# A graph layer's scatter: six gather buffers instead of four, and row numbers for the scatter computed on ScalarE

**Profiler page.** How to read it: one execution, slowest core, us unless ns; L and a number is a source line. 1 busy time by engine, 2 the same in 40 slices (tenths; PEclk the granted TensorE clock), 3 DMA queues, 4 the chain that set the end, 5 groups by cost and what they waited for, 6 DMA issues and landing times.

```text
span 1192.3 us, 18930 instructions
## 1 busy us (share of the span) xinstructions
PE 1040.8 (87%) x7080; PEld 673.5 (56%) x7080; DVE 1060.6 (89%) x1681; ACT 581.3 (49%) x1287; POOL 681.1 (57%) x447
## 2 busy tenths in 40 slices
PE   5888888888876999999999999899999999999993
PEld 5877777777762445555455555455555444555541
DVE  7999999999954999988989899999999998999990
ACT  6777777677752344434444344444443444444340
POOL 3344334434435067666676666766666666776754
PEclk9999999999995899999999999999999999999997
DMA  8888888888873466666676666666666666666642
GB/s 260 275 286 288 280 281 293 283 277 285 297 286 117 159 198 186 180 164 191 199 202 182 171 163 197 203 199 186 184 182 181 190 202 202 194 182 175 173 96 28
DMA packets 75254, 246.78 MB, mean 207 GB/s; under 512 B 11038, under 2 KB 40574, under 8 KB 68892
## 3 DMA queue, kind: packets, MB, share of 16 engines
q1 hardware_dynamic: 37436, 213.28, 50.7%
q0 software_dynamic: 37728, 32.30, 17.2%
HBM read 165.32 MB, written 80.22 MB: 206 GB/s over the span
## 4 chain that ended last, share of the span: by engine, by line
DMA 29%; DVE 28%; POOL 28%; issue 10%; PE 4%; ACT 0%; POOLq 0%; SPq 0%; DVEq 0%; ACTq 0%
DMA out<-msg,row_i 27%; POOL out L619 20%; DVE r L525 8%; POOL xg L613 7%; DVE bst L512 7%; DVE prod L543 6%; DVE mv L516 2%; DMA out<-prod 2%; DVE prod L592 1%; PE psum L242 1%; DMA prod<-x 1%; DVE r L527 1%; DVE rstd L529 1%; DVE nbias L531 1%; PE psum L271 1%
## 5 line engine op out<-in xcount | busy, mean ns | idle before, releaser
L619 POOL DMA_INDIRECT out<-msg,row_i x196 | 331.5, 1691 | 227.9 <-DMA out<-msg,row_i 145.7
L592 DVE TENSOR_TENSOR prod<-psum,attr 128x2048 f32<-128x2048 f32 x147 | 332.0, 2286 | 42.9 <-PE psum L271 25.0
L308 PE MATMUL psum<-prod,w_sb 128*32 128x512 f32 x1176 | 264.0, 598 | 1.7 <-DVE prod L600 1.7
L628 POOL TENSOR_TENSOR prod<-prod,bu_all 128x1280 f32<-128x1280 f32 x49 | 142.4, 2907 | 200.7 <-DVE prod L543 196.3
L242 PE MATMUL psum<-prod 128*128 128x160 f32 x1568 | 234.6, 303 | 18.0 <-DVE prod L543 18.0
L613 POOL DMA_INDIRECT xg<-h_rows,dst_all x196 | 205.6, 1049 | 76.4 <-issue 59.4
L242 PEld LDWEIGHTS psum<-prod 128*128 128x128 f32 x1568 | 217.7, 191 | 27.9 <-ACT prod L398 27.2
L391 ACT ACTIVATE prod<-prod,nbias,rstd 128x160 f32<-128x160 f32 x392 | 171.3, 507 | 87.0 <-DVE nbias L531 87.0
L308 PEld LDWEIGHTS psum<-prod,w_sb 128*32 128x32 f32 x1176 | 64.6, 110 | 187.2 <-issue 158.9
L600 DVE TENSOR_TENSOR prod<-psum,attr 128x3072 f32<-128x3072 f32 x49 | 164.1, 3349 | 0.0
L586 DVE TENSOR_TENSOR prod<-psum,attr 128x2048 f32<-128x2048 f32 x49 | 111.9, 2283 | 25.7 <-PE psum L271 13.2
(11 more groups left out here) (63 smaller groups left out, 1594.1 us busy)
## 6 DMA issues: line engine op xcount, KB each, us to landing
attr<-attr_t SPq DMA_DIRECT2D x49, 2048.0 KB
prod<-x SPq DMA_DIRECT2D x48, 640.0 KB, 4.9
h_rows<-prod SPq DMA_DIRECT2D x48, 640.0 KB, 6.0
out<-prod SPq DMA_DIRECT2D x48, 640.0 KB, 4.5
src_row<-src_rows SPq DMA_DIRECT2D x49, 256.0 KB, 6.7
xg<-h_rows,dst_all POOLq DMA_INDIRECT x196
out<-msg,row_i POOLq DMA_INDIRECT x196
prod<-wu_top_blocks SPq DMA_DIRECT2D x1, 640.0 KB, 6.9
```

What stands on the lines that cost most here:

```text
L308: nc.tensor.matmul(bank[4][32 * h:32 * h + 32, :], w[:, 32 * h:32 * h + 32], p, start=(m == 0), stop=(m == 5))
L592: nc.vector.tensor_tensor(p_v[s][:, i], bank[far + i % 2].unsqueeze(1).unsqueeze(1).broadcast_to([P, 2, 2, CHUNK]), attr[:, s, 0:2 + i:1 + ...
L619: nc.gpsimd.indirect_dma_start(out=out, out_offset=bass.IndirectOffsetOnAxis(ap=row_i[:, k % 2, t:t + 1], axis=0), in_=msg[:, k % 2, t, 0: ...
L628: nc.gpsimd.tensor_tensor(xb[:, g % 2], x_sb[:, g % XS], bu_all[:].unsqueeze(1).broadcast_to([P, RPP, D]), ALU.add).then_inc(xb_ready, 1)
```

**Starting point.**

| what | value |
|---|---|
| time, median of 3 | 1197.65 us (1196.62 to 1205.97) |
| the profiled execution, time | 1194.12 us |
| the profiled execution, span | 1192.3 us |
| VectorE busy | 1060.6 us (89%) |
| TensorE busy | 1040.8 us (87%) |
| GpSimd busy | 681.1 us (57%) |
| ScalarE busy | 581.3 us (49%) |
| chain that ended last, by engine | DMA 29%, VectorE 28%, GpSimd 28%, issue 10%, TensorE 4% |
| TensorE busy, 400 to 600 us | 187.42 of 200 us |
| VectorE busy, 400 to 600 us | 185.77 of 200 us |

**Computes.**

```python
edge_index = jnp.stack([src, dst])
h = jnp.maximum(_layernorm(x), 0.0)
row, col = edge_index
tp = fctp_messages(h[col], edge_attr_32, W1, W2, W3, W4)
messages = tp @ Wm + bm
agg = jax.ops.segment_sum(messages, row, num_segments=N_NODES)
upd = jnp.concatenate([h, agg], axis=-1) @ Wu + bu
out = x + h + upd
```

**Modification.**

`NXG`, the number of buffers of gathered rows, goes from 4 to 6, so GpSimd issues 24 gathers before the first scatter and each later gather is for the chunk six further on. `rows` moves from VectorE, where it ran two chunks later between two products, to ScalarE, right behind the copies of the same chunk's messages. There it is two ReLU activations with a semaphore wait between them (the first makes 0 of a found marker, the second turns 0 into 1 and anything large into 0) and four activations of one column each that form the row number. The marker constants change with it, and VectorE sets one more constant at the start.

```diff
--- before.py
+++ after.py
@@ -27,7 +27,7 @@
 SPARE = 2 * P
 OUT_ROWS = N_NODES + SPARE
 W = D + 2
-NXG = 4
+NXG = 6
 STEPS = 7
 
 
@@ -109,7 +109,8 @@
         tp_a, tp_b = sb("tp_a", [P, CHUNK]), sb("tp_b", [P, CHUNK])
         raw_msg = sb("raw_msg", [P, TPC, W])
         msg = sb("msg", [P, 2, TPC, W])
-        shift = sb("shift", [P, 2, TPC])
+        later, again = sb("later", [P, 2, TPC]), sb("again", [P, 2, TPC])
+        after = sb("after", [P, 1])
         row_i = sb("row_i", [P, 2, TPC], i32)
 
 
@@ -467,6 +468,23 @@
             nc.scalar.activation(wc_a[:], bank[6][:, 0:D], ACT.Copy).then_inc(w_ready, 1)
             nc.scalar.activation(wc_b[0:1], bank[7][0:1, 0:D], ACT.Copy).then_inc(w_ready, 1)
             nc.scalar.activation(wc_b[MUL0:P], bank[7][MUL0:P, 0:D], ACT.Copy).then_inc(w_ready, 1)
+            def rows(k):
+                s = k % 2
+                act.wait_ge(msg_ready, 2 * k + 2)
+                found = msg[:, s].rearrange("p (h t) w -> p h (t w)", t=2)[:, :, D:2 * W:W + 1]
+                nc.scalar.activation(later[:, s].rearrange("p (h t) -> p h t", t=2), found, ACT.Relu,
+                                     scale=place[:, 4:5], bias=after[:]).then_inc(row_step, 1)
+                act.wait_ge(row_step, 2 * k + 1)
+                nc.scalar.activation(again[:, s], later[:, s], ACT.Relu, scale=-10.0, bias=one[:]).then_inc(row_step, 1)
+                act.wait_ge(row_step, 2 * k + 2)
+                if k >= 2:
+                    act.wait_ge(added, 16 * (2 + TPC * (k - 1)))
+                for t in range(TPC):
+                    at = TPC * k + t
+                    last = nc.scalar.activation(row_i[:, s, t:t + 1], again[:, s, t:t + 1], ACT.Identity,
+                                                scale=to_spare[:, at // 2, at % 2:at % 2 + 1], bias=src_f[:, at:at + 1])
+                last.then_inc(row_ready, 1)
+
             act.wait_ge(place_ready, 1)
             gathered_out(0)
             for k in range(NC + 1):
@@ -484,12 +502,14 @@
                     raw_out(k - 1, 1)
                     msg_out(k - 1, 0)
                     msg_out(k - 1, 1)
+                    rows(k - 1)
 
 
         @block.vector
         def _(dve):
             nc.vector.memset(eps_ap[:], EPS)
             nc.vector.memset(one[:], 1.0)
+            nc.vector.memset(after[:], 2.54)
             nc.vector.memset(tp_b[0:MUL0, :], 1.0)
             nc.vector.memset(wc_b[0:MUL0, :], 0.0)
             nc.vector.memset(zero_rows[:], 0.0).then_inc(prep, 1)
@@ -563,19 +583,9 @@
             nc.vector.tensor_copy(raw_msg[:, :, D:W], place[:, 0:4].rearrange("p (t c) -> p t c", t=2).unsqueeze(1)
                                   .broadcast_to([P, 2, 2, 2])).then_inc(place_ready, 1)
 
-            def rows(k):
-                s = k % 2
-                dve.wait_ge(msg_ready, 2 * k + 2)
-                found = msg[:, s].rearrange("p (h t) w -> p h (t w)", t=2)[:, :, D:2 * W:W + 1]
-                nc.vector.scalar_tensor_tensor(shift[:, s].rearrange("p (h t) -> p h t", t=2), found, place[:, 4:5],
-                                               to_spare[:, 2 * k:2 * k + 2], ALU.is_gt, ALU.mult).then_inc(row_step, 1)
-                dve.wait_ge(row_step, k + 1)
-                nc.vector.tensor_tensor(row_i[:, s], shift[:, s], src_f[:, TPC * k:TPC * k + TPC],
-                                        ALU.add).then_inc(row_ready, 1)
-
             dve.wait_ge(y_out[0], arrivals(NG - 1, 2))
             dve.wait_ge(y_out[1], 16 * (NG // 2))
-            for k in range(NC + 2):
+            for k in range(NC):
                 s = k % 2
                 if k < NC:
                     near, far = halves(k)
@@ -591,16 +601,12 @@
                         dve.wait_ge(v_fill, 2 * k + 1 + i // 2)
                         nc.vector.tensor_tensor(p_v[s][:, i], bank[far + i % 2].unsqueeze(1).unsqueeze(1).broadcast_to([P, 2, 2, CHUNK]),
                                                 attr[:, s, 0:2 + i:1 + i], ALU.mult).then_inc(product, 1)
-                        if i == 1 and k >= 2:
-                            rows(k - 2)
                         if i >= 1:
                             dve.wait_ge(product, STEPS * k + 1 + 2 * i)
                             nc.vector.tensor_tensor(p_v[s][:, 0, 1], p_v[s][:, 0, 1], p_v[s][:, i, 1], ALU.add).then_inc(product, 1)
                     dve.wait_ge(y_fill, k + 1)
                     nc.vector.tensor_tensor(p_y[s], psum[:, near:near + 2].unsqueeze(2).broadcast_to([P, 2, 3, CHUNK]),
                                             attr[:, s, 1:4].rearrange("p k u e -> p u k e"), ALU.mult).then_inc(product, 1)
-                elif k >= 2:
-                    rows(k - 2)
 
 
         @block.gpsimd
@@ -677,7 +683,7 @@
     spot = _np.arange(P)
     spread = (spot[:, None] % MUL1 == spot[None, :] // 4).astype(_np.float32)
     late = spread * (spot[:, None] >= 96)
-    own = (2.0 ** (60 - _np.arange(P, dtype=_np.float64))).reshape(P, 1)
+    own = (1.75 ** (64 - _np.arange(P, dtype=_np.float64))).reshape(P, 1)
     arrays = {
         "x": get("x")[:, hid],
         "dst_cols": dst.reshape(NC * TPC, P).T,
@@ -695,7 +701,7 @@
         "wu_bot": wu_low, "bu": get("L0_gnn_bu").reshape(D)[hid], "eye": eye[:P, :P],
         "delta": _np.repeat(eye[:MUL1, :MUL1], 4, axis=0),
         "select": _np.stack([spread, late], axis=1),
-        "places": _np.concatenate([own, 0 * own + 2.0 ** 70, 0 * own, own, 2.5 * own, own], axis=1).astype(_np.float32),
+        "places": _np.concatenate([own, 0 * own + 4 * own[0], 0 * own, own, -1 / own, own], axis=1).astype(_np.float32),
         "spare": (N_NODES + _np.arange(P, dtype=_np.float32).reshape(P, 1) + _np.array([[0, P]], _np.float32)),
     }
     nc = _bacc.Bacc("TRN2", target_bir_lowering=False, num_devices=1)
```

**Outcome.** The edit saved 2.8% of the run time.

The changed kernel took 1164.7 us (median of 4 runs, 1160.71 to 1174.2) against 1200.97 us of the kernel before (median of 4, 1196.62 to 1205.97): a ratio of 0.9718, with a 95% interval of 0.9671 to 0.9766. The profiled execution was the longest of its four, 1174.2 us, with a span of 1172.4 us. The mean granted clock was 0.962 to 0.967 in the four runs and 0.968 in the profiled run before, so the gain does not come from the clock. Where the runs of a kernel lie far apart, medians over all its runs stand beside the ratio, since the ratio and its interval take only the runs near the kernel's quickest.

A forecast was written before the change was run, and what follows sets the result against it. The prediction took GpSimd's serial scatter chain to bound the edge phase. Savings of 8 + 2 + 4 = 14 us took 1197.65 to about 1183 us, and calmer DMA perhaps 2 more: 1181 us, range 1158 to 1200.

The forecast's parts named there:

- The sign and the range: Whole kernel: 1181 us forecast, 1158 to 1200, with chance 0.60 of faster by over 1%.
- the sum of 14 us: Whole kernel: 8 us from moved gathers, 2 from the late wait, 4 from the earlier scatter start, off 1197.65 us.
- The scatter chain sets the pace, 16.15 us a chunk, and the buffers leave it as it is: Edge phase: GpSimd's serial scatters, waiting 145.7 us for landings, set the pace; two more buffers leave its work per chunk unchanged.
- Row numbers on ScalarE: the chain starts 4 us earlier: Before the first scatter: row numbers right behind the messages start the scatter chain some 4 us earlier than 415.44.
- Six small activations take some 3 us: ScalarE, behind chunk 0's messages: the six row-number activations with their waits may take 3 us.
- TensorE's wait for gathered rows brings nothing by itself, and the message buffers will hold TensorE instead: Edge phase: no gain from TensorE's 51.6 us wait; it runs ahead, then message buffers needing the scatter two chunks back hold it.
- Eight gathers moved to the idle time save 8 us, the late wait 2 more: Gathers moved into GpSimd's 31.23 us idle: two more chunks at 12.15 instead of 16.15 us, plus 2 us of late wait.
- A slightly calmer DMA may add 2 us: DMA traffic: slightly calmer transfers may save 2 us more, from about 1183 to 1181 us.
- VectorE's two operations are off the path: VectorE, each chunk: it loses two tiny operations that lie off the path, with no saving counted.
- The way to slower: Edge phase: shifted attribute load meets both pairs, half of 43 chunks lose 1.5 us, 1215 us; slower by over 1%: 0.11.

**Why the prediction was right in sign and half in size.**

**The main cause.** Most of the gain comes from when a chunk's row numbers are there, not from the engine that works them out, and it needs no more than four gather buffers. With the row numbers on VectorE as before and four gather buffers, but computed one or two products sooner, the median was 1167.47 us against 1195.88, 0.976 of it (ratio of the runs near the quickest 0.9725, 0.9664 to 0.9786); the full change brought 0.970 (0.9718). With them on ScalarE and four buffers, but 2.6 us later, it took 1196.69 us (ratio 1.0039): nothing. Row numbers that are there sooner let a chunk's second pair of scatters be issued 3.8 us sooner (at 418.14 instead of 421.92 us in chunk 0), while the attribute load, the 2048 KB of edge attributes for a later chunk, comes at the same time (422.25 and 422.40 us). That pair has then landed when the next one begins, 7.3 us after it instead of 11.1. As long as this holds, GpSimd waits less for landings: 1.2 us a chunk in chunks 1 to 4 of the changed kernel and 2.0 in chunks 0 to 35 with the rows sooner on VectorE, against 3.0 before. With all attribute loads but two left out, the kernel before took 1132.78 us and the changed one 1131.46: without the loads the change is worth 1.3 us, not 36.

**The sign and the range: right.** The forecast was 1181 us, 1158 to 1200, faster by over 1%; measured were 1164.7 us and a gain of 36.3 us (1200.97 less 1164.7) against some 17 forecast. That the time fell inside the range was in part luck: in the profiled run the start of the scatters and the end of the kernel, where the sum of 14 us had all its terms, gave 6.3 us (4.1, 5.2 and -3.0), and 13.6 us came from the chunks between, where it had none.

**"The scatter chain sets the pace, 16.15 us a chunk, and the buffers leave it as it is": wrong, and this is the step that lost the other half.** I took the landing waits as a fixed cost of a chunk. They are no constant of the chain: they hang on where the attribute load falls. In chunks 1 to 4 of the changed kernel the scatters kept 14.7 us a chunk, where the sum had 16.15. Over chunks 0 to 42 of the profiled run (the slowest of four) the change saved 13.6 us, where the sum had none. The other three runs were 7.6 to 13.5 us quicker; there is no trace of them, and that longer stretches at the quick pace made the difference is likely but not shown. I had set the 6.12 us landing in the steady stretch beside the 3.39 us one late in the run, and named the attribute load as the difference, but only as a risk. It was the gain.

**"Row numbers on ScalarE: the chain starts 4 us earlier": right in size (411.37 instead of 415.44 us), wrong in worth.** Those 4 us were counted once, at the start. They also shift the scatters against the load, chunk after chunk, until something slips.

**"Six small activations take some 3 us": right.** From the end of the message copy at 408.44 to the last row number at 410.45 us it was 2.0 us, and 2.9 to the first scatter.

**"TensorE's wait for gathered rows brings nothing by itself, and the message buffers will hold TensorE instead": right as to the waits.** The first went from 51.6 us to none, and ScalarE's wait for a free message buffer grew from 21.1 to 155.8 us. With six buffers alone the first was gone too, and three of four runs were slower than before; the fourth, 1147.84 us, keeps it from being shown that nothing can be gained there.

**"Eight gathers moved to the idle time save 8 us, the late wait 2 more": mechanism right, size half.** From chunk 43 to the last pair the run saved 5.2 us. The first chunk without gathers had a pair that met a load and waited 5.98 us with no gathers to hide it; 3.0 us were lost again behind the last pair.

**"A slightly calmer DMA may add 2 us": not seen.** No row stood behind this term. From 420 to 620 us the DMA share rose from 0.65 to 0.71 and the traffic from 188 to 204 GB/s.

**"VectorE's two operations are off the path": right as work, wrong as a place.** With them gone to ScalarE and the row numbers late there is no gain (1196.69 us). But where they stand in VectorE's order sets when the scatters start.

**The way to slower, "TensorE's lead puts the load on both pairs, 1215 us": a near relative of the mechanism exists.** With six buffers and the row numbers left late on VectorE three of four runs took 1229.85 to 1267.19 us, in the profiled one 17.97 us a chunk. It was one pair that met the load, from chunk 8 on in every chunk and for 8 to 10 us, and not both. In the changed kernel this shows only in spells: chunks of 17.9 to 19.0 us from chunk 16 to 19 of the profiled run, and single ones of 20.8 and 21.0 us, with stretches near 14.7 between them.

**What the two buffers do.** Alone they made three of four runs slower and one quicker (1147.84 us), so what they are worth by themselves is open. With the early row numbers the full change took 1164.7 us (1160.71 to 1174.2) and the same with four buffers 1169.52 us (1149.43 to 1184.76), medians of 0.970 and 0.976 to their own kernel before: the ranges overlap, so a gain of the buffers in time is not shown. What is seen in the traces is that they let TensorE run on while the scatters fall behind: 200.00 of 200 us busy from 420 to 620 us, against 188.81 with four buffers and the same early row numbers. Why the changed kernel leaves the bad spells and the one with six buffers alone does not is open. In the latter VectorE waited 65.9 us behind the message copy for its row numbers, a wait that the changed kernel cannot have; that this is the reason was not tried.

**How long a pair takes to land, by its distance to the load.** Over the profiled runs with all loads, for the pairs whose landing stands in a chain of waits, counted from the start of the pair's second scatter: with the load issued within 0.2 us of it 8 to 10 us, with the load issued some 5 us before it 4.9 to 7.7 us, with no load in flight mostly 3.3 to 3.5 us. With the load issued 1.4 to 1.5 us behind it four pairs of the changed kernel took 3.1 to 3.2 us, as if there were no load, and single ones up to 5.2 us; with the load only 1.0 to 1.1 us behind it five took 4.5 to 9.5 us. So half a microsecond can decide over several. The traces also suggest why the distance is so often 1.5 us. Of the scatters of the kernels before and after, all 36 whose issue took over 1.9 us (1.6 is usual) began while VectorE ran one of its additions from SBUF to SBUF, and ended 1.4 to 1.5 us after that addition. The pair's second scatter then starts some 1.8 us after the addition, and the load is issued some 3.3 us after it, when VectorE's last product (3.35 us) ends. No run was made on this. "DMA: Bandwidth & Descriptors" in the Trainium skill, section "Queues, rings and completion order", states that each DMA engine takes turns between the queues it has work for, a packet at a time. By that rule a small scatter would not stand behind a whole large load, but would share every engine with it. The traces agree in so far as a pair met by the load lands late, but mostly before the load would have (9.4 us); the turns themselves show in no run here.

**What to carry to other kernels.**

When a short dependent transfer on the critical chain takes twice as long in one stretch as in another, look for the large transfer that is issued beside it and for what sets the distance between the two; a few microseconds of shift there can be worth more than the work that was moved. Do not take such a wait as a fixed cost in a sum. To find out whether an engine's load or its timing matters, put the same operations elsewhere in the same engine's order: that separates the two. And a deeper buffer on one side of a loop can move the tie to the next shallow buffer, and fix the distance at a worse place, as six gather buffers in front of two message buffers did in three runs of four.

**What the runs showed that I had not expected.**

Around the same loads and scatters several paces settle: 14.7 us a chunk with the load 1.5 us behind the second pair, about 16.1 with four buffers and the load between the two pairs, about 18 with six buffers and the load issued together with a pair. One program can pass from one pace to another, too: the changed kernel took 14.7 us a chunk in some stretches and 17.9 to 19.0 in another, and with six buffers alone one run took 1147.84 us and another 1267.19. What makes a run change its pace, or keep it, no run shows. Without the attribute loads all eight runs of the two kernels lie between 1130.91 and 1133.68 us. So here the spread of runs was itself a sign of a distance that isn't held, and a single profile shows one history of it.
